# Tokens mapped by thirds, and the last batch finished third by third

**Trace summary.** The page is one execution under the profiler, slowest core; times in us unless marked ns, Lnnn a source line. Parts: engine busy times, 40 slices in busy tenths (PEclk is TensorE's granted clock), DMA queues, the critical chain, the costliest instruction groups (busy, mean ns, idle before and its releaser), DMA issues.

```text
span 960.1 us, 19722 instructions
## 1 busy us (share of the span) xinstructions
PE 856.3 (89%) x7026; PEld 545.6 (57%) x7026; DVE 725.6 (76%) x1395; ACT 690.9 (72%) x992; POOL 261.0 (27%) x207
## 2 busy tenths in 40 slices
PE   3549999999999999999999999999999989998854
PEld 2325655665666656665666556665656556664543
DVE  4217788888788878888788878888788867889631
ACT  2347877877878787887878787887878777786411
POOL 6524112522135312432135212522031210110011
PEclk9667999999999999999999999999999989999965
DMA  4599998999899998999899998999899979998100
GB/s 131 140 330 337 383 369 282 384 375 365 270 353 356 376 301 286 373 372 350 269 367 362 374 297 303 374 361 351 266 373 343 359 252 304 374 386 290 29 11 15
DMA packets 131983, 292.64 MB, mean 305 GB/s; under 512 B 17290, under 2 KB 37368, under 8 KB 131888
## 3 DMA queue, kind: packets, MB, share of 16 engines
q1 hardware_dynamic: 75312, 150.73, 47.7%
q10 hardware_dynamic: 49152, 130.70, 36.1%
q0 software_dynamic: 7424, 9.97, 3.6%
HBM read 139.12 MB, written 133.58 MB: 284 GB/s over the span
## 4 chain that ended last, share of the span: by engine, by line
PE 67%; DVE 14%; ACT 6%; DMA 5%; issue 4%; POOL 1%; SPq 1%; DVEq 0%; ACTq 0%; POOLq 0%
PE ps_turn L727 19%; PE ps_out L742 13%; PE ps_key L715 10%; PE ps_pos L703 10%; DVE s_shifted L1200 7%; DVE s_shifted L1204 3%; PE ps_side L604 2%; PE ps_side L679 2%; DMA scratch_raw<-s_raw 2%; ACT s_raw L933 2%; PE ps_side L632 2%; DMA s_shifted<-scratch_raw 1%; PE ps_side L689 1%; ACT s_probs_t L953 1%; PE ps_side L650 1%
## 5 line engine op out<-in xcount | busy, mean ns | idle before, releaser
L1200 DVE CUSTOM_DVE_ANT_0 s_shifted<-ps_key,s_shifted 128x708 f32<-128x708 f32 (+1 forms) x384 | 342.7, 893 | 128.6 <-PE ps_key L715 121.3
L953 ACT ACTIVATE s_probs_t<-ps_turn 118x768 f32<-118x768 f32 (+1 forms) x384 | 292.2, 761 | 88.1 <-PE ps_turn L727 73.7
L933 ACT ACTIVATE s_raw<-ps_pos 128x708 f32<-128x708 f32 (+1 forms) x375 | 286.1, 763 | 75.1 <-PE ps_pos L703 63.6
L727 PE MATMUL ps_turn<-s_ident,s_shifted 128*118 128x128 f32 (+1 forms) x2304 | 299.9, 266 | 13.4 <-ACT s_probs_t L953 10.7
L727 PEld LDWEIGHTS ps_turn<-s_ident,s_shifted 128*118 128x118 f32 (+1 forms) x2304 | 256.1, 137 | 55.4 <-issue 22.4
L1204 DVE TENSOR_SCALAR s_shifted<-s_shifted,s_top 128x708 f32<-128x708 f32 (+1 forms) x384 | 270.4, 704 | 13.7
L703 PE MATMUL ps_pos<-s_pos_pack,s_q_pack 99*128 99x354 bf16 (+1 forms) x750 | 181.0, 323 | 19.3 <-ACT s_raw L933 13.3
L715 PE MATMUL ps_key<-s_k_pack,s_q_pack 96*128 96x354 bf16 (+1 forms) x768 | 183.0, 319 | 14.3 <-DVE s_top L1200 12.5
L742 PE MATMUL ps_out<-s_probs_t,s_v_ones 118*32 118x256 f32 (+1 forms) x2304 | 175.4, 378 | 0.6 <-ACT s_probs_t L953 0.6
L703 PEld LDWEIGHTS ps_pos<-s_pos_pack,s_q_pack 99*128 99x128 bf16 (+1 forms) x750 | 60.2, 103 | 99.2 <-issue 56.6
L715 PEld LDWEIGHTS ps_key<-s_k_pack,s_q_pack 96*128 96x128 bf16 (+1 forms) x768 | 68.6, 101 | 81.4 <-DVE s_top L1200 47.0
(11 more groups left out here) (157 smaller groups left out, 669.4 us busy)
## 6 DMA issues: line engine op xcount, KB each, us to landing
scratch_raw<-s_raw ACTq DMA_DIRECT2D x160, 709.0 KB, 8.2
s_shifted<-scratch_raw SPq DMA_DIRECT2D x160, 708.0 KB, 8.6
scratch_raw<-s_raw ACTq DMA_DIRECT2D x32, 443.1 KB, 6.3
s_shifted<-scratch_raw SPq DMA_DIRECT2D x32, 442.5 KB, 6.9
s_k_pack<-s_parts SPq DMA_DIRECT2D x96, 88.5 KB, 5.7
s_patches<-patches POOLq DMA_DIRECT2D x8, 588.0 KB, 7.6
s_q_pack<-s_parts SPq DMA_DIRECT2D x96, 48.0 KB, 4.7
s_q_pack<-s_parts SPq DMA_DIRECT2D x96, 40.5 KB, 5.7
```

Source lines behind the costliest of these rows:

```text
L727: last = pe.transpose(tiles3(ps_turn, ROWS)[0:TP, j // 3, j % 3, 0:rows], shifted[n // GROUP % SHIFT_RING][0:rows, hh, j * TP:(j + 1) * TP ...
L933: act.activation(raw[w % RAW_RING][0:rows, hh, 1:SEQ + 1].rearrange("p (a n) -> p a n", a=2), bank[0:rows, :, 0:HALF], ACT.Copy).then_inc( ...
L953: act.activation(probs_t[m % 2][0:TP, hh, :, at:at + rows].rearrange("p (a b) n -> p a b n", a=2), tiles3(ps_turn, ROWS)[0:TP, :, :, 0:row ...
L1200: dve.tensor_tensor_reduce(out=both, in0=ps_key[0:rows, :, 0:HALF], in1=both, scale=1.0, scalar=-3.0e38, op0=ALU.add, op1=ALU.max, accum_o ...
```

**Timings so far.**

- time, median of 3 (lowest to highest): 957.93 us (957.22 to 958.01)
- profiled execution: its own time / its span: 961.95 / 960.1 us
- TensorE matmul busy: 856.3 us (89%)
- VectorE busy: 725.6 us (76%)
- ScalarE busy: 690.9 us (72%)
- GpSimd busy: 261.0 us (27%)
- chain that ended last: PE 67%, DVE 14%, ACT 6%, DMA 5%, issue 4%

**Reference program.**

```
h = concat([patches @ w.T + b, table[x_txt]])            # (8, 708, 128)
y = layernorm(h)
qkv = y @ Wqkv                                           # 8 heads of 16 channels
score = relative_shift((q + v_bias) @ (pe @ Wpos)) + (q + u_bias) @ k
h = h + (softmax(score / 4) @ v) @ Wproj + bproj
y = layernorm(h)
ll, lh, hl, hh = haar_dwt2(y)                            # pairs of tokens x pairs of channels
ll_new = gelu(interp(ll, 128) @ fc1.T + fc1_b) @ fc2.T + fc2_b
h = h + haar_idwt2(ll_new, lh, hl, hh)
```

**Change tried.** Tokens are mapped by thirds: third s holds the tokens 236 s to 236 s + 235, and in it token 236 s + 2 p + r lies in partition p, tile 2 s + r. So a third needs only the query rows of its own two steps of each unit. The image's 196 tokens then lie in the tiles 0 and 1 alone: their turn takes 2 transposes instead of 6 and one copy instead of three. The index array, the gathers, the order in which the turned norm is written and the store follow the new mapping; the norm's turn is done as 4 and 2 tiles instead of 3 and 3.

In the last batch alone, the dense layers of batch 6 go into earlier slots (27 to 38), the two thirds of V's weighing ahead of the last are done with two tiles in a slot and read out sooner, and the first third's projection, norm and low band are side jobs of the slots 38 to 47, as are the turn and the division of the second third. Behind the slots the remaining pieces of the three thirds are interleaved; centering, normalizing and adding go from GpSimd to VectorE, which leaves GpSimd the inverse root; the Gelu table is loaded early by one activation on a column; each third is stored on its own by the queues of SyncE (112 rows) and ScalarE (6 rows), not by GpSimd's.

```diff
-SIDE = {"emb": 1, "emb_turn": 2, "norm_turn": 2, "proj": 4, "v": 2, "heads": 3, "back": 2, "out": 2,
+SIDE = {"emb": 1, "emb_turn": 1, "norm_turn": 2, "proj": 4, "v": 2, "heads": 3, "back": 2, "out": 2,
         "low": 1, "fc1": 4, "fc2": 1}
...
+SPAN = SEQ // LOWS
+WHOLE = IMG // 2
+FOUR = 4
...
+LAST = BATCH - 1
+LAST_FC1, LAST_GELU, LAST_FC2 = (27, 28, 29, 30), 31, (33, 34, 35, 36, 37, 38)
+END_TURN, END_DIVIDE, END_BACK, END_TAKE, END_PROJECT, END_ADD, END_SQUARE, END_VAR, END_LOW, END_TURN_LOW = (
+    38, 39, 40, 41, 42, 43, 44, 45, 46, 47)
+END_SECOND_TURN, END_SECOND_DIVIDE = 46, 47
+END_ROWS = 112
...
+def hurried(b, m):
+
+    return b == LAST and m in (THIRDS_B - 3, THIRDS_B - 2)
...
+        end_banks = [ps_pos[:, 0], ps_out[:], ps_key[:, 1]]
+        end_wide = [ps_side[:], ps_key[:, 0], ps_turn[:, 0]]
+        end_out = ps_pos[:, 1]
...
+        def end_rows(s, at, to):
+            return out[LAST].rearrange("(s p r) c -> s p (r c)", s=LOWS, r=2)[s, at:to], \
+                h[at:to, tiles_of(s), :].rearrange("p j c -> p (j c)")
...
+            for s in range(LOWS):
+                sp.wait_ge(result_ok, LAST + s + 1)
+                dst, src = end_rows(s, 0, END_ROWS)
+                sp.dma_start(dst, src).then_inc(end_stored, 16)
+            sp.wait_ge(end_stored, 16 * LOWS)
...
+                    at = WHOLE if j < 2 else 0
                     pool.indirect_dma_start(
-                        h[IMG // TILES:, j, :], None, io["table"],
-                        bass.IndirectOffsetOnAxis(ap=index[:, j:j + 1], axis=0),
+                        h[at:, j, :], None, io["table"],
+                        bass.IndirectOffsetOnAxis(ap=index[0:TP - at, j:j + 1], axis=0),
...
-                pool.dma_start(out[b].rearrange("(p j) c -> p j c", j=TILES), fin_h[:]
-                               ).then_inc(result_stored, 16)
+                pool.dma_start(out[b].rearrange("(s p r) c -> p s r c", s=LOWS, r=2),
+                               fin_h[:].rearrange("p (s r) c -> p s r c", r=2)).then_inc(result_stored, 16)
...
+                if not next_:
+                    pool.tensor_tensor(h[:], h_now[:], spread_to(b_proj[:], [TP, TILES, CH], 1),
+                                       ALU.add).then_inc(biased, 1)
...
-            add_bias(BATCH - 1)
-            fin_center(BATCH - 1)
-            fin_normalize(BATCH - 1)
-            store_result(BATCH - 1)
+            for s in range(LOWS):
+                pool.wait_ge(fin_var_ok, LAST + s + 1)
+                pool.tensor_tensor(rstd[:, tiles_of(s)], var[:, tiles_of(s)], minus_half[:, tiles_of(s)], ALU.pow
+                                   ).then_inc(fin_rstd_ok, 1)
...
-                for i in range(3):
-                    j = 3 * a + i
-                    n = (IMG - j + TILES - 1) // TILES
-                    last = pe.transpose(three(CH, bank)[0:n, i, :], emb_t[:, j:IMG:TILES], ident[:])
+                for r in range(2):
+                    last = pe.transpose(three(CH, bank)[0:WHOLE, r, :], emb_t[:, r:IMG:2], ident[:])
                 last.then_inc(filled["emb_turn"], 1)
 
             def turn_normed(b, a, bank=None):
                 bank = fill("norm_turn", b, a, bank)
                 pe.wait_ge(normed_ok, count(b, 1, 1))
-                for i in range(3):
-                    last = pe.transpose(three(TP, bank)[:, i, :], normed[:, 3 * a + i, :], ident[0:TP, 0:TP])
+                for i in range((FOUR, TILES - FOUR)[a]):
+                    last = pe.transpose(bank[:, i * TP:(i + 1) * TP], normed[:, FOUR * a + i, :], ident[0:TP, 0:TP])
...
-                        last = pe.transpose(bank[0:TP, at:at + 128], out_t[g][:, 2 * c + i:SEQ:TILES], ident[:])
+                        last = pe.transpose(bank[0:TP, at:at + 128], out_t[g][:, SPAN * c + i:SPAN * (c + 1):2], ident[:])
...
-                j = n % THIRD - PV_FROM
-                if 0 <= j < TILES and exists(b, n - THIRD, SLOTS_B):
-                    weigh(b, n // THIRD - 1, j)
+                m, j = n // THIRD - 1, n % THIRD - PV_FROM
+                if j >= 0 and exists(b, n - THIRD, SLOTS_B):
+                    if not hurried(b, m):
+                        if j < TILES:
+                            weigh(b, m, j)
+                    elif 2 * j < TILES:
+                        weigh(b, m, 2 * j)
+                        weigh(b, m, 2 * j + 1)
+
+            def end_weigh(k):
+
+                t, rows = k % STEPS, rows_of(k % STEPS)
+                pe.wait_ge(expd, SLOTS_B * LAST + GROUP * (k + 1))
+                if t == STEPS - 2:
+                    pe.wait_ge(pos_read, BATCH * SLOTS_B)
+                at = t % 2 * ROWS
+                for j in range(TILES):
+                    for hh in range(GROUP):
+                        last = pe.matmul(end_out[hh * VW:(hh + 1) * VW, at:at + rows], v_ones[UNITS - 1][:, j, hh, :],
+                                         probs_t[1][0:TP, hh, j, at:at + rows], start=(j == 0), stop=(j == TILES - 1))
+                if t == STEPS - 1:
+                    last.then_inc(weighed, 1)
+
+            def end_turn_heads(s):
+                pe.wait_ge(out_read, THIRDS_B * LAST + THIRDS_B - LOWS + s + 1)
+                if s == 0:
+                    pe.wait_ge(pos_read, BATCH * SLOTS_B)
+                if s == LOWS - 1:
+                    pe.wait_ge(summed, BATCH * SLOTS_B)
+                for i in range(2):
+                    for g in range(UNITS):
+                        at = (i * UNITS + g) * 128
+                        last = pe.transpose(end_banks[s][0:TP, at:at + 128],
+                                            out_t[g][:, SPAN * s + i:SPAN * (s + 1):2], ident[:])
+                last.then_inc(filled["heads"], 1)
+
+            def end_turn_back(s):
+                pe.wait_ge(emptied["heads"], ended("heads", s))
+                for i in range(2):
+                    last = pe.transpose(end_banks[s][:, i * TP:(i + 1) * TP], heads[:, 2 * s + i, :], ident[0:TP, 0:TP])
+                last.then_inc(filled["back"], 1)
+
+            def end_project(s):
+                pe.wait_ge(emptied["back"], ended("back", s))
+                for i in range(2):
+                    last = pe.matmul(end_banks[s][0:TP, i * CH:(i + 1) * CH], end_heads_n[:, 2 * s + i, :], w_proj[:],
+                                     start=True, stop=True)
+                last.then_inc(filled["out"], 1)
+
+            def end_turn_low(s):
+                pe.wait_ge(low_ok, LAST + s + 1)
+                alone(pe)
+                pe.transpose(end_banks[s][0:LOW, 0:TP], end_low[:, s, :], ident[0:TP, 0:TP]).then_inc(filled["low"], 1)
+
+            def end_widen(s):
+                pe.wait_ge(emptied["low"], ended("low", s))
+                if s == 0:
+                    pe.wait_ge(emptied["fc2"], reached("fc2", LAST - 1))
+                if s == 1:
+                    pe.wait_ge(summed, BATCH * SLOTS_B)
+                if s == 2:
+                    pe.wait_ge(expd, BATCH * SLOTS_B)
+                for c in range(CHUNKS):
+                    last = pe.matmul(end_wide[s][:, c * TP:(c + 1) * TP], w_up[:, c * 128:(c + 1) * 128],
+                                     end_low_t[:, s * TP:(s + 1) * TP], start=True, stop=True)
+                last.then_inc(filled["fc1"], 1)
+
+            def end_narrow(s):
+                for c in range(CHUNKS):
+                    pe.wait_ge(activated, LAST + CHUNKS * s + c + 1)
+                    last = pe.matmul(end_banks[s][0:TP, 0:LOW], end_hidden[s][:, c, :], fc2_t[:, c, :],
+                                     start=(c == 0), stop=(c == CHUNKS - 1))
+                last.then_inc(filled["fc2"], 1)
...
+                at_fc1, at_fc2 = (AT_FC1, AT_FC2) if next_ else (LAST_FC1, LAST_FC2)
+                if before and n in at_fc1:
+                    widen(b - 1, at_fc1.index(n))
+                if before and n in at_fc2:
+                    narrow(b - 1, at_fc2.index(n))
+                if not next_:
+                    if n == END_TURN:
+                        end_turn_heads(0)
+                    if n == END_BACK:
+                        end_turn_back(0)
+                    if n == END_PROJECT:
+                        end_project(0)
+                    if n == END_SECOND_TURN:
+                        end_turn_heads(1)
+                    if n == END_TURN_LOW:
+                        end_turn_low(0)
...
-            last_b = BATCH - 1
-            for n in range(SLOTS_B, SLOTS_B + THIRD):
-                tail(last_b, n)
-            pe.wait_ge(summed, BATCH * SLOTS_B)
-            for c in range(3):
-                turn_heads(last_b, c, free[c])
-            for a in range(2):
-                turn_back(last_b, a, free[(3, 0)[a]])
-            for a in range(2):
-                project_out(last_b, a, free[1 + a])
-            turn_low(last_b, free[3])
-            for c in range(CHUNKS):
-                widen(last_b, c, free[c])
-            for c in range(CHUNKS):
```

(237 more changed lines are left out.)

53 lines of the change are left out of this document (21 added, 32 removed).

**Outcome.** Slower: a run takes 4.4% more time than it did.

The kernel became slower: 999.50 us (996.21 to 1010.91, 4 runs) against 957.97 us (957.22 to 959.41) for the kernel before, a ratio of 1.044 with a 95% interval of 1.040 to 1.048. The profiled execution's span grew from 960.1 to 994.3 us.

The account below looks back on a forecast made before the run. It took nearly full TensorE and VectorE to bound the last batch's slots, and a serial chain at half clock the tail: 957.9 - 20 + 5 - 1.5 - 3 = 938.4 us, predicted as 939, range 931 to 947.

Parts of the forecast that it names:

- strongest way to slower: Last batch's slots: TensorE-VectorE loop stalls 15 us; 1 KB stores and changed gathers cost 1.5 us a batch: about 961; slower 0.03.
- The tail: Behind the last slot: 44.1 us after VectorE's last lowering shrink to 24 through pieces a third as large, 20 less.
- the bias add's stretching of the lowering: Last batch's slots: the bias add no longer stretches VectorE's lowering to 2.08 us, so 1.5 us return.
- The price of the slots: Last ten slots: the first third's 5.8 us of VectorE and 2.5 us of TensorE work, charged at 5 us.
- The mapping: Each batch's embedding turn: four of six turns and two of three VectorE copies go, 0.4 us a batch, 3 us.

**Why the prediction was wrong.**

The prediction was 939 us, 19 us faster; measured were 999.5 us, 41.5 us slower. The main cause is one line: the result of batches 0 to 6 is stored in the pattern of thirds, three strided 1 KB pieces for each partition in a single transfer on GpSimd's queue, which took 21.5 us instead of 7.2. With the old store pattern put back in the changed kernel it took 946.4 us; with the new pattern alone in the kernel before, 1019.1 us; with the same pieces sent as three transfers, 950.2 us.

1. *The store was no term of the sum.* This is the step that failed. The prediction named stores in 1 KB pieces only as a part of its strongest way to slower, together with the gathers, at 1.5 us a batch. The store went from 7.2 to 21.5 us (medians): where it was alone, its data was on the way two packets at a time where the old pattern mostly had 14 or 15. Batches 2 to 5 grew by 11.2 to 12.7 us each over those with the old pattern put back. The size of the pieces was not the matter, as the three transfers of the same pieces show, and the gathers cost nothing: 10.5 us before and 10.4 after.

2. *Who waits for the store was not asked.* GpSimd waits for its store in place, with the index load, the gathers and the key and query splits behind it in order. The kernel before had 3.15 us of slack there: the split was ready that long ahead of ScalarE's copy. The store took 14.25 us longer and the split came 13.3 us later, so ScalarE waited 10.35 us for it, and the exponentials and thus every engine of the slots waited with it. GpSimd is busy only 27% of the span, and that share hid that its order of work carries a chain with 3 us to spare. With two buffers, so that GpSimd does not wait at once, ScalarE's wait vanished and the kernel took 970.1 us: 29 of the 53 us that the pattern costs. The other 24 us remained. Some 12 of them are VectorE's subtractions beside GpSimd's store issue and the copies and adds that now follow it at once, up to 2.64 us instead of 0.59; whether the slow transfer held up other transfers in the rest was not separated.

3. *The tail was right.* It was to save 20 us, and the bias add's stretching of the lowering another 1.5. From VectorE's last score addition to the end there were 47.1 us, and then 24.8: 22.3 us.

4. *The price of the slots was too low, and for another reason.* 5 us were charged for the first third's work in the last ten slots. With the old store pattern the last batch's slots, first to last, took 108.0 us, against 98.5 before: 9.6 us. The last ten steps from one score addition to the next gave only 0.9 of it. Slots 31 to 37, where the Gelu and the first two-tile weighing now lie, gave 2.7 (what in them was not tested), and slots 26 to 30 gave 6.3: there GpSimd's bias add for the last batch runs beside VectorE's low band, which took 2.16 us and ended 0.4 us after the add; with the add moved away it took 0.55. TensorE stood idle for 2.16 us waiting for it, and its granted clock, at 1.00 ahead of that, was 0.65 over the next five us, falling to the lower level of 1.2 GHz for part of them, while the moved dense layers' first matmuls ran; with the add moved away the clock stayed at 1.00. The Trainium skill, page "SBUF — State Buffer", section "Who interferes with whom", says that an operation of VectorE with two inputs in SBUF and one of GpSimd that reads SBUF do not run side by side, the later one waits; the trace agrees (0.55 us alone, 2.16 us beside the add).

5. *The mapping gave at least what was counted.* 3 us were forecast. With the old store pattern the last batch started at 807.1 us instead of 814.6, 7.4 us earlier. 2.6 us of this lie ahead of the first score addition, and with the bias add of the last batch moved besides, which changes nothing there, they were missing: that kernel's last batch started 3.0 us earlier, the one with three transfers 5.4.

Without the store the spans add up: 960.1 - 7.4 + 9.6 - 22.3 = 940.0 us, which is the span of the profiled execution with the old pattern put back. That execution was the fastest of its four; their median is 946.4 us, 15.2 below the 961.5 of the kernel before that was measured beside them, where the forecast was 19 below. So the rest of the sum was near what happened, with errors that partly cancel (the slots too cheap by 4.6 us, the mapping too small by up to 4.4), and the one transfer that was not priced turned 1.3% faster into 4.4% slower.

**What to carry to other kernels.**

When a layout changes, look at every transfer that follows it, and price each one by its pattern: how many strided pieces for each partition, on which queue. In the profile look at how many of the DMA engines it keeps busy at once, and not only at its bytes and packets. Then ask who waits for it, and how much slack that engine's later work has; the share of busy time does not say. Where a result must go out in several strided blocks on GpSimd's queue, try one transfer for each block (here 950.2 us instead of 999.5); for other shapes than this one no run shows it.

**What the runs showed of the hardware.**

- On GpSimd's queue one transfer of 118 partitions x 3 strided pieces of 1 KB went out in 704 packets, 616 of them of 16 bytes, and took 13.2 us with nothing beside it, 21.5 us (median) beside the transfers of the scores. Alone, exactly two of its data packets were on the way in 8.75 of 9.4 us. As one 3 KB piece for each partition: 59 packets of 6144 bytes, 14 or 15 on the way in 1.1 of 1.7 us, 3.2 and 7.2 us. As three transfers of one piece each, each landed in 6.2 us (median).
- The issue of that transfer held GpSimd for 2.5 us instead of 0.96.
- An index load behind a slow store on the same queue of GpSimd landed only when the store had: 14.3 us of waiting instead of 5.6, with the wait for the store itself taken away.
